# Five parts of the first output projection moved behind the attention slots

### Which function is being tuned?

```python
scores = jnp.einsum('bkgqd,bksd->bkgqs', q, k) * scale
attn = jax.nn.softmax(scores.astype(jnp.float32), axis=-1).astype(q.dtype)
out = jnp.einsum('bkgqs,bksd->bkgqd', attn, v)
out = out.reshape(b, H, q_len, HD).transpose(0, 2, 1, 3).reshape(b, q_len, H * HD)
return out @ Wo.T
...
x = x + _L0_xattn_ref(_layernorm(x, axis=-1), ctx_4096, L0_xattn_Wq, L0_xattn_Wk, L0_xattn_Wv, L0_xattn_Wo)
```

### What was edited?

The first 43 of the 48 parts are spread over slots 2 to 27, and the last five (two of block 14, three of block 15) run in slot 32, right behind the spreading of the last inverse in slot 31. The splits of block 15's weight stand in slot 28. The residuals of blocks 14 and 15 come to stand in slot 33, and that of blocks 0 to 7 waits for both pieces of the second load of `x`, not for the first alone.

```diff
         WO_FIRST = 2
+        WO_HELD, WO_LAST = 5, SLOTS + 4
...
         def out_units_at(k):
 
-            each = 3 * J
+            if k == WO_LAST:
+                return range(3 * J - WO_HELD, 3 * J)
+            each = 3 * J - WO_HELD
             span = SLOTS - WO_FIRST
...
-            return next(k for k in range(SLOTS) if 3 * m + n in out_units_at(k))
+            return next(k for k in range(LAST) if 3 * m + n in out_units_at(k))
+
+        def out_split_slot(m):
+
+            return min(max(out_slot(m, 0) - 1, 0), SLOTS)
...
-                            if k == max(out_slot(m, 0) - 1, 0):
+                            if k == out_split_slot(m):
                                 split_w(N_O + m, m % 2, 2, ACC3 + m - 1, QB)
...
-                            if k == max(out_slot(m, 0) - 1, 0):
+                            if k == out_split_slot(m):
                                 weight_lo(N_O + m, m % 2, 2, QB)
...
-                                dve.wait_ge(x_again, (16, 32, 48)[(m >= J // 2) + (m == J - 1)])
+                                dve.wait_ge(x_again, 48 if m == J - 1 else 32)
```

### What does the profiler show before the change?

How to read it: one execution, slowest core, us unless ns; L and a number is a source line. 1 busy time by engine, 2 the same in 40 slices (tenths; PEclk the granted TensorE clock), 3 DMA queues, 4 the chain that set the end, 5 groups by cost and what they waited for, 6 DMA issues and landing times. The chain is left out here.

```text
span 2218.4 us, 32712 instructions
## 1 busy us (share of the span) xinstructions
PE 2034.4 (92%) x11696; PEld 1162.3 (52%) x11696; DVE 1691.9 (76%) x4498; ACT 730.6 (33%) x1472; POOL 684.3 (31%) x630
## 2 busy tenths in 40 slices
PE   6999999999999999999999999989888999996187
PEld 3555555555555555555555555545444555553023
DVE  7887797887978878978878878779477564566774
ACT  5222203224224233242242242233253332444670
POOL 4200203224224333342242242212343220234590
PEclk8999999999999999999999999999999999998588
DMA  6554434234224333352252332155243333332002
GB/s 269 190 196 157 151 91 151 74 70 133 72 65 132 77 89 105 78 147 69 64 143 72 69 101 74 51 205 203 89 145 106 118 117 152 114 114 77 0 2 118
DMA packets 143562, 246.94 MB, mean 111 GB/s; under 512 B 69619, under 2 KB 94451, under 8 KB 136947
## 3 DMA queue, kind: packets, MB, share of 16 engines
q1 hardware_dynamic: 138804, 236.82, 33.6%
q0 software_dynamic: 4608, 8.20, 1.5%
HBM read 208.67 MB, written 26.21 MB: 106 GB/s over the span
## 5 line engine op out<-in xcount | busy, mean ns | idle before, releaser
L1819 DVE TENSOR_SCALAR_CACHE_REDUCE over<-t,best 128x622 f16<-128x622 f32 x640 | 522.1, 854 | 0.9
L1309 PE MATMUL acc<-c,wkv 128*128 128x411 f16 x2304 | 426.8, 338 | 6.5 <-DMA c<-latent_split 3.5
L721 POOL TENSOR_TENSOR p<-p,p 128x400 f16<-128x400 f32 (+1 forms) x224 | 215.0, 960 | 679.6 <-ACT p L980 679.2
L1322 PE MATMUL acc<-wkv,c 128*128 128x384 f16 (+1 forms) x1920 | 345.4, 332 | 0.0
L978 ACT ACTIVATE p<-stp 128x400 f32<-128x400 f32 (+1 forms) x224 | 112.8, 503 | 653.8 <-PE stp L1383 651.0
L1309 PEld LDWEIGHTS acc<-c,wkv 128*128 128x128 f16 x2304 | 222.1, 98 | 184.0 <-issue 11.8
L1543 PE MATMUL acc<-y_tok,w_c 128*128 128x400 f16 x1536 | 269.3, 335 | 3.8 <-DVE w_c L1756 3.7
L1322 PEld LDWEIGHTS acc<-wkv,c 128*128 128x128 f16 (+1 forms) x1920 | 189.1, 101 | 131.2 <-issue 14.4
L1543 PEld LDWEIGHTS acc<-y_tok,w_c 128*128 128x128 f16 x1536 | 150.3, 98 | 116.9 <-DVE w_c L1756 5.0
L1914 DVE TENSOR_REDUCE head_max<-sco 100x1 f32<-100x822 f32 x128 | 129.4, 1011 | 72.1 <-PE sco L1363 71.6
L1248 PE MATMUL acc<-y,w 128*128 128x400 f16 x960 | 165.8, 336 | 7.6 <-DVE w L1756 6.8
(11 more groups left out here) (276 smaller groups left out, 2899.5 us busy)
## 6 DMA issues: line engine op xcount, KB each, us to landing
t<-ctx SPq DMA_DIRECT2D x64, 722.0 KB, 4.3
c<-ctx SPq DMA_DIRECT2D x128, 361.0 KB, 3.8
w_c<-w SPq DMA_DIRECT2D x32, 1024.0 KB, 4.8
w_a<-wo SPq DMA_DIRECT2D x32, 768.0 KB, 4.4
w<-wq SPq DMA_DIRECT2D x12, 1024.0 KB, 6.8
x<-x SPq DMA_DIRECT2D x4, 1600.0 KB, 11.7
latent_split<-y SPq DMA_DIRECT2D x2, 3200.0 KB, 15.4
out<-x SPq DMA_DIRECT2D x16, 400.0 KB, 2.4
```

The costliest lines, as they stand in the source:

```text
L721: nc.gpsimd.tensor_tensor(p16[0:w, k % 4, 1, :], p32[0:w, k % 2, :], p16[0:w, k % 4, 0, :], ALU.subtract).then_inc(plo_done, 1)
L1309: mm = nc.tensor.matmul(acc[:, K_BANK[m] + h, 0:SH], wkv[:, l, j, m * P:(m + 1) * P], c16[:, r, j, half(h, SH)], start=(j == 0 and l == 0 ...
L1322: mm = nc.tensor.matmul(acc[0:w, V_BANK[n], 0:KD], c16[:, l, j, keys], wkv[:, r, j, KD:2 * KD], start=(j == 0 and (l, r) == (0, 0)), stop= ...
L1819: nc.vector.tensor_scalar(over[:, side, :], t32[:, 2 * (q % TR) + side, NQ:NC], lst[:, side, probe:probe + 1], None, ALU.is_gt, ALU.add, a ...
```

### What were the times without the change?

| | before |
|---|---|
| median of 3 executions | 2216.15 us (2211.84 to 2216.66) |
| the profiled execution's own time | 2220.29 us |
| its span in the trace | 2218.4 us |
| TensorE busy | 2034.4 us (92%) |
| VectorE busy | 1691.9 us (76%) |
| ScalarE busy | 730.6 us (33%) |
| GpSimd busy | 684.3 us (31%) |
| mean granted TensorE clock | 0.959 |

### What was expected?

TensorE was taken to bound the kernel, busy 39.60 of 40 us in the middle of the slots. The sum 10.2 - 2 - 1.5 = 6.7 us won gave 2209.5 us, with a range of 2204 to 2215 us.

### What happened to the run time?

The kernel now needs 0.63% more time.

The changed kernel takes 2229.80 us (median of 6 executions, 2228.92 to 2234.42), the kernel before 2216.17 us beside it. The ratio is 1.0063 with a 95% interval of 1.0052 to 1.0075: 13.6 us slower, where 6.7 us faster was forecast.

A forecast was written before the change was run, and what follows sets the result against it.

The forecast's parts named there:

- the wait for the last batch's output, stored and loaded again, holds the five parts: After the last inverse's spreading TensorE idles 11.04 us; five parts, about 10.2 us, were to fit into that gap.
- the slots shorten by nearly all of the 10.2 us taken out of them, less 2 us for waits on VectorE: In the slots, at most 10.2 us won; TensorE's occasional waits for low parts and maxima give back 2 us.
- The tail, 1.5 us allowed: Behind the slots, block 15's residual delays the second half's first low part and the second weight follows later: 1.5 us lost.
- 1.6 were forecast for this first low part: Behind the slots, the second half's first low part was to end 1.6 us behind `oT`.
- The clock, which was to pay for one of these delays: Behind the slots, a clock that stays up was to pay about as much as one of the tail's delays.
- The way to the other side: Held parts delay the second half's splits, sums and squares; VectorE-bound slots shorten by only 4 us: about 2219 us, no separate chance.

### Why was the prediction wrong?

The main cause of the measured 13.6 us: the change spreads the remaining 43 parts (a part is 12 matmuls of the first half's output projection) thinner over all the slots, and in slots 2 to 23 it was TensorE's parts that hid VectorE's share of each slot (the search, the maxima, the low parts of the weights). With four parts fewer there, TensorE has to wait for VectorE: its waits in these slots grow from 3.1 to 11.8 us, its clock falls behind some of them, and the slots take 130.4 us, not 124.0. With the 43 parts put back in their old slots, and the last five still held, the kernel took 2216.84 us, the time of before (ratio 1.0002, 0.9990 to 1.0015). With the thin spread alone and nothing held it took 2236.00 us (ratio 1.0089, 1.0066 to 1.0112).

- **That the wait for the last batch's output, stored and loaded again, holds the five parts: right.** TensorE idled 11.0 us there; the parts took 11.4 us in it, not the 10.2 forecast, at a mean granted clock of 0.90 from the last spreading to the second half's start.
- **That the slots shorten by nearly all of the 10.2 us taken out of them, less 2 us for waits on VectorE: wrong, and the step that failed.** From the first part to the spreading of the last inverse they grew by 5.7 us, so 15.9 us were lost where 2 were allowed: 9.7 us are longer waits for VectorE's results (12.9 us, not 3.1) and 5.9 us matmuls at a lowered clock behind some of them. The premise was read from a busy share: VectorE was busy 36.8 of 40 us in the middle of the slots, so with 7% less TensorE work per slot the two engines would be nearly even. But each waits for the other within a slot, and in all of slots 2 to 23 TensorE already waited 3.1 us before the change. One low part shows it: the third weight's stood one slot later in VectorE's program, behind two more search steps, and ended at 1480.9 us, 5.8 us later than before, while TensorE, with the same parts behind it, was ready for it only 1.4 us later. TensorE waited 3.6 us, then ran two parts at a lowered clock (7.16 us, not 4.22), and VectorE in turn sat idle 7.4 us until the next scores.
- **It is VectorE's load, not the place of the low parts alone.** With the low parts brought forward to where they had stood, TensorE no longer waited for them but 9.5 us for maxima, normalised outputs and inverses, and the slots, from the first part to the last spreading, came down only from 148.3 to 145.6 us. With 10 of the 25 search steps, some 27 us of VectorE's busy time, taken out of these slots they took 136.0 us (one execution). Before the change, VectorE was busy 102.4 of the 124 us of slots 2 to 23 and 3.8 of the 18.6 us behind them: parts could be taken from the last slots alone. With the five parts of the last three slots held and all others left, slot 24 to the last spreading fell from 18.6 to 10.2 us.
- **The tail, 1.5 us allowed: right in kind, too small, at 7.1 us.** VectorE did take block 15's residual ahead of the second half's first low part. From the last spreading to the second half's first matmul it took 16.4 us, not 12.0: 4.4 us, where 1.6 were forecast for this first low part. Most of the rest is 0.99 us between VectorE's two instructions (where the program has a flag and a branch) and 1.2 us by which the held parts ran slower than forecast. The second half lost another 2.7 us: 1.7 us up to its fifth block, before which it waited 2.2 us in all for the low parts of the next weights and not 0.4, and 1.0 us around a later block that ran at a lowered clock (7.93 us for 36 matmuls that take 6.25). The clock, which was to pay for one of these delays, didn't: the second half's first block took 7.93 us too, so some 3.4 us went to slow matmuls where the kernel before lost some 2.2 us (its first 144 matmuls there took 26.74 us, and 108 later ones 18.43). With that residual moved behind the low part, the way to the second half's first matmul became 13.3 us and the kernel 5.2 us faster by the medians. The old spread and the moved residual together took 2213.72 us (ratio 0.9984, 0.9972 to 0.9996): about 3.5 us of the idea are there to be had.
- **The way to the other side was named, but too small:** slots bound by VectorE that still shorten, by 4 us, a late second half, and 2219 us in all. That the slots could grow was not seen, and slower by over 0.2% was given a chance of 0.05.

The Trainium skill's page "Perfetto Trace Analysis" (section "Optimization Strategy" of "Identifying Performance Opportunities") says that some kernels have several regimes with different most-contended engines, and that interleaving the regimes may then help. The traces show such regimes in VectorE's busy share, 83% in slots 2 to 23 and 20% behind them before the change. What the mixing was worth hung on where the parts were taken from: 13.6 us lost with the thin spread, about 3.5 us won with parts of the last slots alone and the residual moved.

### What carries over to other kernels?

Before work of the busiest engine is moved out of a stage, look at what that work hides: here a second engine at 83 to 92%, with waits in both directions, became the limit before the shares said so, and the stage grew. Take the work from where the other engine is idle, and leave the rest in its slots; a spread that is worked out anew from a smaller count moves everything that hangs on a slot number, here each weight's split and residual. In a tail, look at what the moved work puts ahead of the next stage's first need in each engine's program order.

### What did the runs show of the hardware?

A wait of TensorE could cost more than its length, and the same wait did not always cost the same. After 3.61 us without a matmul, two parts took 7.16 us in the changed kernel and 5.59 us in the run with the moved residual, against 4.22 us at the full clock; the mean granted clock was 0.83 from 1480 to 1500 us, where 1 is 2.4 GHz. After a wait of 1.88 us two parts took 4.22 us in the changed kernel, but 5.91 us in the run with the moved residual, whose program is the same up to there. The two parts began at 1510.32 us; the granted clock was still 1.00 from 1510.0 to 1510.5 us, 0.50 (1.2 GHz) from 1511 to 1513 us and 1.00 from 1514 us on. So it fell after the wait had ended, and rose again within the two parts. The Trainium skill's page "TensorE: Matmul & The Clock Gate" (section "What's actually happening") says of the slow matmuls at a kernel's start that their number is "run-variable". The traces show the like behind a wait in the middle of a kernel, with 4.22 and 5.91 us after the same 1.88 us.
